# One weight transfer of 512 KB for q and k in place of two of 256 KB

## The chip, the cores and the metric

The kernel runs on the 8 cores of one Trainium2 chip. Every core runs the same program on its own 8 of the 64 batches. The metric is the time of the slowest core in microseconds (us), as the device reports it. Each core has a matrix engine (TensorE, PE in the profile, its weight loads PEld), a vector engine (VectorE, DVE), a scalar engine (ScalarE, ACT), GpSimd (POOL), and SyncE (SP), which issues most transfers. A transfer is cut into packets, one for each contiguous run, and the packets are shared out over 16 DMA engines. All arrays are float32.

## The reference, cut to what matters

Two layers in a row, on 64 batches of 64 positions and 256 channels. The first is cross attention with 16 heads of 16 channels, and an MLP; the second is a recurrent block. Only the start of the first layer is touched:

```
h   = concatenate([ctx, x], axis=1)            # 128 keys for each batch
q   = x @ q_w + q_b                            # 64 queries
kv  = h @ kv_w + kv_b                          # k and v, 256 channels each
att = softmax(mask(q . k / 16))                # by head
out = att . v, then @ out_w, + x, rmsnorm, MLP, + x
```

The recurrent block that follows (token mixing, projections, a scan over 64 steps, a gated norm, a feed-forward part) takes the larger part of the time and is the same in both kernels.

## The kernel before

Each core works on two groups of four batches. Channels lie on the 128 partitions, in two halves; the arrays `h_sb` (inputs), `w_sb` (weights) and the rest lie in SBUF. All projection weights with 256 input rows stand side by side in one DRAM array `W` of shape 128 x 2 x 4320, and in `w_sb` in the same layout: first index the partition, second the half, third the column. `W_COLS` gives the columns of each weight; q has columns 0 to 255, k 256 to 511, v 512 to 767, then o, w1 and the others. So for one partition and one half, q's columns are one run of 1 KB, and q's and k's together one run of 2 KB.

`W_PARTS` cuts this array into transfers, and `load_weights` (lines 375 to 377) issues one of them; each has a semaphore of its own in `ld_w`. Part 0 is q, part 4 is k, part 5 is v. ScalarE issues parts 0 and 4 as its first two instructions (lines 706 and 707) and then loads its activation table. SP issues all the others in a hand-written order, `SP_ORDER`: the inputs of group 0 (`h`), the mask, the vector of biases and scales (`vec`), v's weights (part 5), the start states, o's and w1's weights, and so on.

The work of every engine is an order written out by hand (`PE_ORDER`, `ACT_ORDER`, `DVE_ORDER`, `POOL_ORDER`); a piece waits for semaphores and then runs. PE begins with `0:q 0:k0 0:k1 0:sc0`: q's projection (line 445, 8 products of 256 columns), k's projection in two halves (line 470, 8 products of 512 columns), and the first scores (line 510). Ahead of q PE runs 17 products of ones (`WARM`, line 455), which compute nothing, and one more ahead of k0. At line 462 a piece waits for its weights:

```
if piece in ("q", "k0", "k1", "v0", "v1"):
    pe.wait_ge(ld_w[{"q": 0, "k": 4, "v": 5}[piece[0]]].sem, 16)
    wait(pe, h_in[g], g, 16)
```

ScalarE copies q with scale and bias out of PSUM (`qt`, line 735, which needs `vec` and `q_bias`), then the two halves of k (`kt`, line 744), and the scores wait for these.

Of the kernel before, what the change touches and what calls it, by code (L numbers as in the profile page):

```python
# [61 lines left out]
    W_COLS[_name] = (at, at + _n)  # L62
    at += _n
W_TOTAL = at
W_PARTS = (("q", "q"), ("o", "w1"), ("maa1", "Wo"), ("Wfk", "Wfv"), ("k", "k"), ("v", "v"))

# [82 lines left out]
def tokens(order):  # L151

    return [(int(p.split(":")[0]), p.split(":")[1]) for p in order.split()]
# [20 lines left out]
def build(nc, hT, maskT, stT, s0T, W, W2, MAA2, TD2, VEC, MATS, out):  # L174
# [3 lines left out]
    with ExitStack() as ctx:  # L178
# [139 lines left out]
        ld_vec, ld_mats, ld_w2, ld_small = (Event(n, 0) for n in ("vec_in", "mats_in", "w2_in", "small_in"))  # L318
        ld_w = [Event(f"weights_in{i}", 0) for i in range(len(W_PARTS))]
        fills, folded = Event("fills", 0), Event("folded", 0)  # L320
# [50 lines left out]
        def wait(eng, event, g, k):  # L371

            reach(eng, event.name, event.sem, g * event.n + k)

        def load_weights(eng, n):
            lo, hi = W_COLS[W_PARTS[n][0]][0], W_COLS[W_PARTS[n][1]][1]
            eng.dma_start(w_sb[:, :, lo:hi], W[:, :, lo:hi]).then_inc(ld_w[n].sem, 16)
# [3 lines left out]
        @block.sync  # L381
        def _(sp):

            def piece_of(g, piece):
                if piece == "h":
                    sp.dma_start(h_sb[:, g, :, :, :], hT[g, :, :, :, :]).then_inc(h_in[g].sem, 16)
                elif piece == "mask":

                    sp.wait_ge(blank.sem, 1)
                    sp.dma_start(mask_i[0:P:P // PAIRS, :, :, :].rearrange("p g b s -> p (g b s)"),  # L390
                                 maskT[:, :].rearrange("g t -> (g t)").partition_broadcast(PAIRS)).then_inc(mask_in.sem, 16)
                elif piece in ("row0", "row1"):
                    n = int(piece[-1])

                    wait(sp, row_made[n], g, 0)
                    sp.dma_start(st_sb[n][:, :, :], stT[g, :, 1 - n, :, :]).then_inc(st_in[n].sem, 16)
                elif piece == "s0":

                    sp.dma_start(s0_sb[:, g, :, :, :], s0T[g, :, :, :, :]).then_inc(s0_in[g].sem, 16)
                elif piece in ("store1", "store2"):  # L400
                    i = int(piece[-1])

                    wait(sp, fin_made[i], g, 1)
                    sp.dma_start(out[g, :, :, COLS[i]], x2[:, g, :, COLS[i]]).then_inc(out_done.sem, 16)
                elif piece == "loadx":
                    sp.dma_start(vec[:, :], VEC[:, :]).then_inc(ld_vec.sem, 16)
                elif piece == "loadv":
                    load_weights(sp, 5)
                elif piece == "loadc":
                    sp.dma_start(mats[:, :, :], MATS[:, :, :]).then_inc(ld_mats.sem, 16)  # L410
                elif piece == "loado":
                    load_weights(sp, 1)
                elif piece == "loadw":
                    sp.dma_start(w2_sb[:, :, :], W2[:, :, :]).then_inc(ld_w2.sem, 16)
                elif piece == "loadm":
                    sp.dma_start(maa2_sb[:, 0:MIX - 1, :], MAA2[:, 0:MIX - 1, :]).then_inc(ld_small.sem, 16)
                    for i in range(2):
                        sp.dma_start(maa2_sb[DM * i:DM * i + DM, MIX - 1, :], MAA2[0:DM, MIX - 1, :]).then_inc(ld_small.sem, 16)
                    sp.dma_start(td2_sb[0:DD, :], TD2[0:DD, :]).then_inc(ld_small.sem, 16)
                    sp.dma_start(td2_sb[DD:2 * DD, :], TD2[0:DD, :]).then_inc(ld_small.sem, 16)  # L420
                elif piece == "loadr":
                    load_weights(sp, 2)
                elif piece == "loadf":
                    load_weights(sp, 3)

            for g, piece in tokens(SP_ORDER):
                piece_of(g, piece)

            sp.wait_ge(out_done.sem, 16 * 2 * GROUPS)

        @block.tensor
        def _(pe):
# [24 lines left out]
            def piece_of(g, piece):  # L457
# [1 line left out]
                    pe.wait_ge(fills.sem, 1)  # L459
                    multiply_ones(WARM[g, piece], opened(*LENT[g, piece]) if (g, piece) in LENT else opened(g, OPENS[piece][0]))  # L460
                if piece in ("q", "k0", "k1", "v0", "v1"):
                    pe.wait_ge(ld_w[{"q": 0, "k": 4, "v": 5}[piece[0]]].sem, 16)
                    wait(pe, h_in[g], g, 16)
                if piece == "q":
                    project(opened(g, "q"), "q", [h_sb[:, g, k, :, S:KEYS] for k in range(HALVES)]).then_inc(filled_by(g, "q"), 1)
# [233 lines left out]
            for g, piece in tokens(PE_ORDER):  # L699
                piece_of(g, piece)  # L700

        @block.scalar
        def _(sc):
            fn = nc.scalar.activation
            loaded = [ROOTS]
            load_weights(sc, 0)
            load_weights(sc, 4)
            sc.preload_act_table_set(ROOTS)

            def inverse_root(to, of, eps, g, name, made):  # L710
# [563 lines left out]
```

## Time and profile before

| | |
|---|---|
| time, median of 3 runs | 180.01 us (179.68 to 180.17) |
| span of the profiled execution, first to last instruction, slowest core | 156.3 us |
| outside the span, against the median | 23.7 us |
| spans of the eight cores | 155.4 to 156.3 us |
| PE busy | 143.9 us, 92% of the span |
| q's weights: issue on ScalarE's queue, first packets | at 0.75 us, after 3.5 us |

The profile is one execution. It has its span; its own whole time is not listed, and the runs timed are others, so the 23.7 us are the median less the span. Times of a row are microseconds from the first instruction of the core. "DMA to landing" runs from the issue to the moment when the semaphore has its full count.

### The profile page before, as it was taken

How to read it: one execution, taken by the hardware profiler on the slowest of the kernel's cores; microseconds unless marked ns; L12 is line 12 of the kernel's file. 1: busy time of each engine (PE TensorE's matmuls, PEld its weight loads, DVE VectorE, ACT ScalarE, POOL GpSimd, SP SyncE). 2: the span in 40 equal slices, each digit the busy share in tenths (PEclk: the TensorE clock that was granted, in tenths of full speed). 3: DMA queues.
4: the chain of work that ended last, by engine and by line, in shares of the span. 5: the costliest groups of instructions: out<-in, count | busy, mean ns of one | idle time of the engine just before them, and what ended most of it. 6: DMA issues, size and time to landing. Idle time of an engine off the chain costs nothing.

```text
span 156.3 us, 2964 instructions; the slowest of 8 cores (155.4 to 156.3 us)
## 1 busy us (share of the span) xinstructions
PE 143.9 (92%) x1062; PEld 106.5 (68%) x1062; DVE 96.8 (62%) x212; ACT 96.6 (62%) x295; POOL 51.9 (33%) x53
## 2 busy tenths in 40 slices
PE   7997899999999999999999998869989798999890
PEld 2454687488888878788868756436645465699790
DVE  0011757247843533341619779999899999988952
ACT  3062999958999934948920686251341826899660
POOL 2000462702537200000006906099989826000000
PEclk9999999999999999999999999999999999999999
DMA  3899930005870000000000000000000000001102
GB/s 127 214 272 311 338 130 0 0 4 156 160 271 0 0 4 2 0 0 5 0 0 0 0 0 4 0 0 0 0 0 2 4 2 0 2 4 34 34 0 67
DMA packets 4726, 8.40 MB, mean 54 GB/s; under 512 B 1316, under 2 KB 3300, under 8 KB 4584
## 3 DMA queue, kind: packets, MB, share of 16 engines
q1 hardware_dynamic: 4168, 7.69, 16.2%
q10 hardware_dynamic: 544, 0.52, 1.3%
q8 instruction: 8, 0.13, 0.3%
q14 instruction: 6, 0.05, 0.1%
HBM read 7.69 MB, written 0.52 MB: 53 GB/s over the span
## 4 chain that ended last, share of the span: by engine, by line
PE 72%; ACT 10%; DVE 9%; issue 6%; POOL 1%; POOLq 1%; DVEq 0%; ACTq 0%
PE psum L445 23%; PE psum L563 9%; PE psum L455 6%; PE psum L524 5%; PE psum L470 4%; PE psum L477 4%; PE psum L510 3%; PE psum L646 3%; PE psum L536 3%; DVE st L1104 2%; PE psum L450 2%; PE psum L655 2%; ACT L724 2%; PE psum L594 1%; PE psum L582 1%
## 5 line engine op out<-in xcount | busy, mean ns | idle before, releaser
L1165 POOL TENSOR_TENSOR probs<-probs,rsum 128x512 f32<-128x512 f32 x16 | 16.5, 1041 | 34.3 <-DVE rsum L976 34.3
L757 ACT ACTIVATE probs<-psum,neg_max 128x128 f32<-128x128 f32 x64 | 22.8, 434 | 2.1 <-DVE neg_max L971 2.1
L1194 POOL TENSOR_TENSOR rs<-st,rr 128x512 f32<-128x512 f32 x16 | 20.0, 1274 | 8.7 <-DVE st L1104 8.2
L1175 POOL TENSOR_TENSOR xm<-tmp,xs 128x512 f32<-128x512 f32 x10 | 11.9, 1210 | 31.6 <-DVE tmp L1085 31.1
L1104 DVE TENSOR_TENSOR_SCAN st<-decay,psum 128x512 f32<-128x512 f32 x16 | 18.9, 1206 | 0.0
L757 ACT ACTIVATION_READ_ACCUMULATOR probs<-psum,neg_max 128x1 f32 x64 | 17.0, 274 | 0.0
L445 PE MATMUL psum<-xm,w_sb 128*128 128x256 f32 x64 | 16.0, 392 | 0.0
L455 PE MATMUL psum<-ones_bf 128*128 128x512 bf16 x42 | 12.9, 450 | 3.2 <-issue 1.3
L563 PE MATMUL psum<-hid,w_sb 128*128 128x256 f32 x64 | 15.3, 384 | 0.0
L445 PE MATMUL psum<-y,w_sb 128*128 128x256 f32 x64 | 15.1, 381 | 0.0
L445 PEld LDWEIGHTS psum<-xm,w_sb 128*128 128x128 f32 x64 | 11.5, 189 | 4.4 <-issue 1.9
L724 ACT ACT_TABLE_LOAD x11 | 14.1, 1283 | 0.2
L971 DVE TENSOR_REDUCE neg_max<-psum 128x4 f32<-128x512 f32 x16 | 10.3, 681 | 5.3 <-PE psum L514 5.3
L563 PEld LDWEIGHTS psum<-hid,w_sb 128*128 128x128 f32 x64 | 11.9, 190 | 2.2 <-issue 0.7
L445 PEld LDWEIGHTS psum<-y,w_sb 128*128 128x128 f32 x64 | 11.8, 190 | 1.6 <-issue 0.2
L455 PEld LDWEIGHTS psum<-ones_bf 128*128 128x128 bf16 x42 | 4.3, 112 | 10.5 <-issue 7.6
L1097 DVE TENSOR_TENSOR psum<-psum,kk 128x504 f32<-128x504 f32 x16 | 10.4, 678 | 0.5 <-ACT psum L856 0.5
L445 PE MATMUL psum<-hid,w_sb 128*128 128x128 f32 x64 | 8.4, 282 | 0.7 <-DVE hid L918 0.7
L524 PE MATMUL psum<-mats,probs 128*128 128x128 f32 x64 | 9.0, 275 | 0.0
L981 DVE COPY probs_t<-psum 128x512 f32<-128x512 f32 x8 | 5.4, 687 | 5.6 <-PE psum L536 3.9
L1085 DVE SCALAR_TENSOR_TENSOR tmp<-psum,vec,sx 128x256 f32<-128x256 f32 x16 | 6.8, 477 | 3.4 <-PE psum L594 3.4
L790 ACT ACTIVATE hid<-psum,vec 128x256 f32<-128x256 f32 x16 | 6.6, 475 | 3.4 <-PE psum L445 1.9
(136 smaller groups left out, 263.7 us busy)
## 6 DMA issues: line engine op xcount, KB each, us to landing
w_sb<-W SPq DMA_DIRECT2D x1, 1504.0 KB, 9.7
w_sb<-W SPq DMA_DIRECT2D x1, 1280.0 KB, 10.1
h_sb<-hT SPq DMA_DIRECT2D x2, 512.0 KB, 7.4
w_sb<-W SPq DMA_DIRECT2D x1, 1024.0 KB, 12.4
w_sb<-W SPq DMA_DIRECT2D x1, 768.0 KB, 13.5
w_sb<-W ACTq DMA_DIRECT2D x2, 256.0 KB, 6.3
maa_sb<-MAA SPq DMA_DIRECT2D x1, 512.0 KB, 3.4
out<-x SPq DMA_DIRECT2D x4, 128.0 KB, 2.1
```

The lines of the kernel that those rows point to most:

```text
L445: last = mm(to[:, n * width:(n + 1) * width], w(name, k, m * P, m * P + P), rhs[k], start=(k == 0), stop=(k == 1))
L455: mm(to, ones_bf[:, :], ones_bf[:, :].unsqueeze(1).broadcast_to([P, 4, P]), start=True, stop=True)
L524: last = nc.tensor.transpose(to[:, n * P:(n + 1) * P], probs[:, u % PROBS, n, :], mat("ident"))
L563: last = mm(to[:, m * T:(m + 1) * T], w2_sb[:, 2 * n + i, m * P:(m + 1) * P], hid[:, n % 2, i, :], start=(n == 0 and i == 0 and m == 0), s ...
L724: sc.preload_act_table_set(sets[0])
L757: last = fn(probs[:, u % PROBS, n, :], bank(g, f"s{u}")[:, n * P:(n + 1) * P], ACT.Exp, bias=neg_max[:, u % PROBS, n:n + 1], accum_out=sum ...
L971: nc.vector.tensor_reduce(neg_max[:, u % PROBS, :], bank(g, f"s{u}").rearrange("p (n k) -> p n k", n=4), AX.X, ALU.max, negate=True).then_ ...
L1097: tt(states(g, n)[:, :, 1:S], states(g, n)[:, :, 1:S], batches(flat(kk[g]))[:, :, 0:S - 1], ALU.mult).then_inc(kv_made.sem, 1)
L1104: nc.vector.tensor_tensor_scan(st[:, n % STATES, :], decay[g][:, :, :, :].rearrange("p h b s -> p (h b s)"), bank(g, f"b{n}"), 0.0, ALU.mu ...
L1165: tt(probs[:, u % PROBS, :, :], probs[:, u % PROBS, :, :], rsum[:, u % PROBS, :].unsqueeze(2).broadcast_to([P, 4, KEYS]), ALU.mult).then_i ...
L1175: tt(xm[:, k % XM, :, :].rearrange("p h (b s) -> p (h b) s", b=GB), tmp[:, k % TMP, :, :].rearrange("p h (b s) -> p (h b) s", b=GB), xs[0] ...
L1194: tt(rs[:, (RH * g + n) % RS, :], st[:, n % STATES, :], flat(rr[g]), ALU.mult).then_inc(rs_made.sem, 1)
```

## The change

Part 0 becomes q and k together, one transfer of 128 x 2 runs of 2 KB, with one semaphore. Part 4 (k) is gone, and v becomes part 4. ScalarE issues one transfer in place of two. PE's pieces q, k0 and k1 all wait for part 0. Where the data lie in `w_sb`, the number of bytes, and everything else are the same.

```
-W_PARTS = (("q", "q"), ("o", "w1"), ("maa1", "Wo"), ("Wfk", "Wfv"), ("k", "k"), ("v", "v"))
+W_PARTS = (("q", "k"), ("o", "w1"), ("maa1", "Wo"), ("Wfk", "Wfv"), ("v", "v"))
...
                 elif piece == "loadv":
-                    load_weights(sp, 5)
+                    load_weights(sp, 4)
...
                 if piece in ("q", "k0", "k1", "v0", "v1"):
-                    pe.wait_ge(ld_w[{"q": 0, "k": 4, "v": 5}[piece[0]]].sem, 16)
+                    pe.wait_ge(ld_w[{"q": 0, "k": 0, "v": 4}[piece[0]]].sem, 16)
                     wait(pe, h_in[g], g, 16)
...
             load_weights(sc, 0)
-            load_weights(sc, 4)
             sc.preload_act_table_set(ROOTS)
```

## Rows read from the trace of the kernel before

**Rows 1.** The page's first lines: the span, and TensorE's busy time.

```profile
span 156.3 us, 2964 instructions; the slowest of 8 cores (155.4 to 156.3 us)
PE 143.9 (92%) x1062; PEld 106.5 (68%) x1062; DVE 96.8 (62%) x212; ACT 96.6 (62%) x295; POOL 51.9 (33%) x53
```

**Rows 2.** The spans by core.

```profile
core 0: 156.3 us, clock 1.000
core 1: 155.4 us, clock 0.997
...
core 4: 155.7 us, clock 0.998
...
core 7: 156.2 us, clock 0.996
```

**Rows 3.** Core 0, the chain of work that ended last: start, length, what.

```profile
1.00 6.34 PE psum L455 x17
7.33 1.73 PE psum L445 x8
9.06 0.22 PE psum L455
9.28 3.45 PE psum L470 x8
...
12.81 0.70 ACT kt L744
```

**Rows 4.** Core 0, instructions in order of time: start, length, engine, line, count.

```profile
0.75 1.29 ACTq L377 DMA_DIRECT2D w_sb<-W  x2
...
5.67 0.15 PEld L455 LDWEIGHTS psum<-ones_bf 128*128 128x128 bf16 x1 [0.28 <-issue]
6.09 0.75 PEld L455 LDWEIGHTS psum<-ones_bf 128*128 128x128 bf16 x4 [0.27 <-issue]
...
6.96 1.70 PEld L445 LDWEIGHTS psum<-h_sb,w_sb 128*128 128x128 f32 x8
7.17 1.89 PE L445 MATMUL psum<-h_sb,w_sb 128*128 128x256 f32 x8
...
8.90 0.41 PEld L470 LDWEIGHTS psum<-h_sb,w_sb 128*128 128x128 f32 x2
...
9.31 1.93 ACT L735 ACTIVATE qt<-psum,q_bias,vec 128x256 f32<-128x256 f32 x4 [5.96 <-DVE minus_b L924]
```

**Rows 5.** Core 0, transfers issued by 1 us, then ScalarE's two: KB, median landing.

```profile
w_sb<-W ACTq DMA_DIRECT2D x1, 256.0 KB, 6.0
...
w_sb<-W ACTq DMA_DIRECT2D x2, 256.0 KB, 6.3
```

**Rows 6.** Core 7, the same two, and the start of q.

```profile
w_sb<-W ACTq DMA_DIRECT2D x1, 256.0 KB, 6.1
...
w_sb<-W ACTq DMA_DIRECT2D x2, 256.0 KB, 6.4
...
6.90 1.99 PE L445 MATMUL psum<-h_sb,w_sb 128*128 128x256 f32 x8 [0.25 <-DMA w_sb<-W]
```

**Rows 7.** Core 4, the start of q, and k's first weight load.

```profile
6.53 1.89 PE L445 MATMUL psum<-h_sb,w_sb 128*128 128x256 f32 x8
...
8.29 0.37 PEld L470 LDWEIGHTS psum<-h_sb,w_sb 128*128 128x128 f32 x2 [0.15 <-DMA w_sb<-W]
```

**Rows 8.** Core 1, the start of q.

```profile
6.18 1.89 PE L445 MATMUL psum<-h_sb,w_sb 128*128 128x256 f32 x8
```

**Rows 9.** Core 0, DMA from 3.0 to 3.5 us: packets, MB, share of 16 engines.

```profile
q1 hardware_dynamic: 44, 0.18, 93.2%
```

**Rows 10.** Core 0, DMA from 4 to 6 us and from 6 to 8 us.

```profile
q10 hardware_dynamic: 402, 0.39, 75.4%
q1 hardware_dynamic: 46, 0.04, 7.7%
...
q1 hardware_dynamic: 422, 0.32, 76.1%
q10 hardware_dynamic: 122, 0.11, 16.4%
```

More of the change, by code:

```diff
@@ L64 @@
 W_TOTAL = at
-W_PARTS = (("q", "q"), ("o", "w1"), ("maa1", "Wo"), ("Wfk", "Wfv"), ("k", "k"), ("v", "v"))
+W_PARTS = (("q", "k"), ("o", "w1"), ("maa1", "Wo"), ("Wfk", "Wfv"), ("v", "v"))
 V_COLS = {}
@@ L407, in piece_of @@
                 elif piece == "loadv":
-                    load_weights(sp, 5)
+                    load_weights(sp, 4)
                 elif piece == "loadc":
@@ L461, in piece_of @@
                 if piece in ("q", "k0", "k1", "v0", "v1"):
-                    pe.wait_ge(ld_w[{"q": 0, "k": 4, "v": 5}[piece[0]]].sem, 16)
+                    pe.wait_ge(ld_w[{"q": 0, "k": 0, "v": 4}[piece[0]]].sem, 16)
                     wait(pe, h_in[g], g, 16)
@@ L706, in _ @@
             load_weights(sc, 0)
-            load_weights(sc, 4)
             sc.preload_act_table_set(ROOTS)
```

## The prediction

> **What bounds the kernel now.** I read the page first. PE is busy for 143.9 of 156.3 us [rows 1], so a change of the first transfers can only count through the moment at which PE's real work starts. I then took the chain of work that ended last [rows 3]. In its first 13 us the reader sees no transfer at all: 17 products of ones, q's projection, one product of ones, k's projection, then ScalarE's copy of k. No piece of it is named as waiting for weights.
>
> Next I asked whether that start reaches the end. The spans by core [rows 2] and the start of q on four of them [rows 4, 6, 7, 8] give, span less start: core 0 156.3 - 7.17 = 149.1; core 1 155.4 - 6.18 = 149.2; core 4 155.7 - 6.53 = 149.2; core 7 156.2 - 6.90 = 149.3 us. So a core ends 149.1 to 149.3 us after its first q product, whatever happened before. The time is that of the latest core, so the whole question is: when does q start on the latest core, before and after?
>
> Two things set it. One is the 17 products of ones. Their weight loads stand 0.42 us apart up to 6.09 us on core 0, and the last four fit in 0.75 us [rows 4]. 512 columns in about 0.43 us are 1.2 GHz, and in half of that 2.4 GHz. PE was busy with ones all the time before the clock rose. On core 1 it rose early enough for q to start 1 us sooner [rows 8]. The other is the landing of q's weights. On core 0 they were issued at 0.75 and took 6.0 us [rows 4, 5]: landed at 6.75, when the ones still ran, and q's first weight load came at 6.96. Slack 0.2 us. Core 7 is the other kind. Issued at the same time, 6.1 us [rows 6]: landed at 6.85, and q's product there starts at 6.90 with a wait for this transfer. Core 7 is gated by q's weights and ends only 0.1 us ahead of core 0.
>
> k's weights: the median landing of the two transfers on core 0 is 6.3 us and one is 6.0, so the other took 6.6; issued half of 1.29 us behind the first, at 1.39, it landed at 8.0 [rows 4, 5]. k's first load came at 8.90 [rows 4], so 0.9 us of slack. On core 7 the same sum gives 6.7 us, landed at 8.1 [rows 6]. On core 4, where q started early, k did wait, for 0.15 us at 8.29 [rows 7]; that core is 0.6 us ahead of the latest one.
>
> **The change part by part.** *ScalarE issues one transfer fewer.* Its queue is free 0.64 us (half of 1.29 [rows 4]) sooner, and the table load behind it starts so much sooner. ScalarE's first piece is `qt` at 9.31, after 5.96 us of idle time [rows 4], so this is worth nothing on the path. Without that idle cover it would be worth 0.64 us.
>
> *k's own wait goes.* It is worth 0.15 us on core 4 and nothing on the latest core, where the load came 0.9 us early. Worth 0.
>
> *q now waits for 512 KB in place of 256 KB.* This is the term that counts. What the trace has not is a 2 KB packet, so I bound its landing from both sides. Not sooner than q's 256 KB alone: 6.75 on core 0, 6.85 on core 7. Sooner than that would buy core 0 nothing, as the ones run to 6.96; and core 7 would gain its last 0.25 us, which is not the latest core's time. Not later than k's landing now: 8.0 and 8.1, since the bytes are the same and the issue earlier.
>
> Between them I go by packets. From 3.0 to 3.5 us the engines moved only the 4 KB packets of the inputs: 93.2% of 16 engines times 0.5 us, 7.46 us for 44 packets, 170 ns each [rows 9]. From 4 to 6 us ScalarE's queue (q10) had 75.4% of 32 us for 402 packets of 1 KB, 60 ns each [rows 10]. A straight line between them gives 97 ns at 2 KB, an estimate. Each engine now carries 16 + 16 packets of 1 KB, 1.92 us; after it 16 of 2 KB, 1.55 us. Counted back from k, the landing is 0.37 us sooner: 7.6 on core 0, 7.7 on core 7. Counted forward from q, an engine has 16 x (97 - 60) = 0.59 us more to do: 7.35 and 7.45. I take the forward one. The tail of k's transfer (q10 has 122 of its packets after 6 us, beside 422 of SP's queue [rows 10]) is shared with the transfers behind, and a combined transfer has half the packets left to send through that crowd.
>
> The Trainium skill weighs in here. Its page "DMA: Bandwidth & Descriptors", section "Why small descriptors are slow (HBM only)", puts the loss of a packet at a fixed 3 cycles or so beside one cycle for every 32 bytes, 35 cycles for 1 KB and 67 for 2 KB, an estimate of 4% saved over the 512 KB. The rows say 1.55 against 1.92 us, 19%. By the page the landing would be about k's of today, near 8.0, and the time near the slow rival's below. The sum here goes by the rows.
>
> The sum: q starts 0.05 us behind the landing, as on core 7 now (6.85 to 6.90 [rows 6]). Core 0: 7.40, end 7.40 + 149.1 = 156.5 us. Core 7: 7.50, end 7.50 + 149.3 = 156.8 us. Latest now 156.3, so the span grows by 0.2 (if core 0 decides) to 0.5 us (if the latest-fed core does, as it must in that execution). What goes with it is the whole chain, q, k, the copies and the scores; nothing behind absorbs it, as the constant 149 us shows. The profiled span lies 23.7 us below the median of 180.01, and that part does not change. Which core is fed last, and by how much, differs between executions, so I take 0.4: 180.4 us.
>
> *Moved or renumbered.* v's transfer has the same place in SP's order and only another semaphore. `vec` and the mask now have fewer packets of ScalarE's queue ahead. They may land a little sooner, which is worth nothing: `qt` ends at 11.24 and `kt`'s second half starts at 12.81 [rows 3, 4], so ScalarE has time there. If `vec` were a microsecond later it would begin to cost.
>
> **The rivals.** *A (slower by over 0.3%): the combined transfer lands like k's today.* Place: PE's wait ahead of q. At 8.0 on core 0 and 8.1 on core 7 q would start at 8.05 and 8.15, ends 157.2 and 157.4; core 4 with k at 8.28 would start at 8.33 and end at 157.5. That is 0.9 to 1.2 us more, 181.1. It decides from a landing of 7.65 on core 7, where the loss is 0.3% (0.54 us). For it: q10 is down to 16.4% of the engines from 6 to 8 us [rows 10], so the end of a transfer on the last engine is not set by bytes; and the count back from k gives 7.6 to 7.7, right at the point. Against it: half the packets.
>
> *B (no difference at all): the ones still cover it.* If engines are held back by the number of packets and not by bytes, 256 packets of 2 KB land like 256 of 1 KB, at 6.75 to 6.85, and nothing moves: 180.0. For it: from 4 to 6 us q10 was nearly alone (7.7% for SP's queue) and had 75.4% of the engines [rows 10], so something other than the bytes paced it.
>
> *C (faster by over 0.3%): one landing fewer to wait for.* k lands 1.25 us behind q on core 0 (8.0 less 6.75). If in the timed executions k's wait is what holds the latest core, then the change takes up to this off: 178.8. It decides when k lands over 0.5 us later than PE has finished q, that is over 1.4 us later than in this trace on core 0. For it: core 4 waited 0.15 us [rows 7]. Against it: that wait was on an early core. The same page of the Trainium skill, section "Rules for kernel authors", asks to coalesce many small transfers into one large; taken as a gain here it would be this case. In the rows the two transfers overlap almost wholly, and the wait that remains is for more data.
>
> **How the numbers follow.** Within 0.3% is about what a measurement of this kernel can tell from no change. The likeliest case, landing between q's and 7.6, costs 0.1 to 0.5 us: 0.40 for it and 0.12 for B, both "same", 180.0 to 180.5. A, with the upper part of my estimate for core 7: 0.34, slower. C and chance differences in how early the clock rises: 0.14, faster. Same 0.52, slower 0.34, faster 0.14. The range goes from 179.7 (a little of C and the spread of the runs shown) to 181.1 (the end of A).
>
> **What the profile after would show.** One issue on ScalarE's queue of about 0.64 us, 272 packets on q10 in place of 544, the table load at about 1.4 us. Landing of the 512 KB on each core between 6.7 and 8.0, q's product within 0.1 us of it where that is after the ones. No wait of k's on any core. Span less start of q still 149.1 to 149.3 us. A 2 KB packet near 97 ns. The prediction is wrong if the landing is so early that the ones cover it everywhere, if it is over 7.7 on a core, or if the 149 us change, which would mean that something behind the start moved.

## The result, and the profile after

The first comparison gave 169.99 us as the median of four executions of the changed kernel (159.13 to 180.68) and 180.02 us for the kernel before (179.68 to 180.17, four executions), ratio 0.885 with an interval of 0.8805 to 0.8895. The repeated comparison gave 159.69 and 158.59 us, ratio 1.0064 (1.0043 to 1.0085): 0.64% slower.

Both kernels take either about 159 us or, in executions where two or more cores are granted a clock of about 0.83, about 180 us (7 of 23 executions of the kernel before in a later comparison, 2 of 4 of the changed kernel here), and the 0.885 sets the kernel before at 180 against the changed kernel at 159, an inference, as the clocks of its four executions are not listed. So the 0.885 is taken as no effect of the change (180.47 and 180.68 against 180.02 us would be 0.3% slower), and what is left to explain is the 0.64%.

The profiled execution of the changed kernel took 159.51 us. Its longest span is 157.7, so 1.8 us lie outside. These are the page's first lines and the spans by core:

```profile
span 157.7 us, 2963 instructions; the slowest of 8 cores (156.1 to 157.7 us)
PE 143.0 (91%) x1062; PEld 106.1 (67%) x1062; DVE 96.8 (61%) x212; ACT 96.7 (61%) x295; POOL 51.8 (33%) x53
```

```profile
core 0: 156.4 us, clock 0.999
core 1: 157.2 us, clock 1.000
core 2: 156.6 us, clock 1.000
core 3: 157.7 us, clock 0.999
core 4: 157.4 us, clock 0.997
```

Before, all cores lay between 155.4 and 156.3 [rows 1, 2]. Now cores 1, 3 and 4 (and 6, with 157.2) are late by about 1 us. The chain of work that ended last, on core 3, has what the chain of before [rows 3] did not have, a transfer at its head. The first line gives the shares of the stretch from 0 to 20 us, the others start, length and what:

```profile
by line: DMA w_sb<-W 38.3%; PE psum L470 17.2%; PE psum L510 11.7%; PE psum L445 10.0%; ACT probs L756 7.6%; DVE neg_max L970 3.5%; ACT kt L743 3.5%; issue 3.1%; PE psum L455 1.1%; PE psum L514 0.9%; ACTq L357 0.1%
...
0.75 7.65 DMA w_sb<-W
8.40 0.04 issue
8.45 1.99 PE psum L445 x8
```

The same core in order of time. One issue of 0.63 us stands where two took 1.29 [rows 4], the table load follows 0.6 us sooner, the ones end at 6.18, and PE then has nothing to do for 2.27 us:

```profile
0.75 0.63 ACTq L377 DMA_DIRECT2D w_sb<-W  x1
1.00 5.18 PE L455 MATMUL psum<-ones_bf 128*128 128x512 bf16 x17 [1.00 <-POOL ones_bf L1153]
1.41 1.28 ACT L707 ACT_TABLE_LOAD   x1 [1.41 <-PEq L1266]
8.45 1.99 PE L445 MATMUL psum<-h_sb,w_sb 128*128 128x256 f32 x8 [2.27 <-DMA w_sb<-W]
```

The start of q on core 1 is 7.91 us. On core 0 it is 7.13, as there the ones still cover the landing:

```profile
7.91 1.99 PE L445 MATMUL psum<-h_sb,w_sb 128*128 128x256 f32 x8 [0.17 <-DMA w_sb<-W]
```

```profile
7.13 1.89 PE L445 MATMUL psum<-h_sb,w_sb 128*128 128x256 f32 x8
```

Span less start: core 0 149.3, core 1 157.2 - 7.91 = 149.3, core 3 157.7 - 8.45 = 149.3 us; the other five lie between 149.1 and 149.3. The rest of the kernel is the same to 0.1 us. All of the loss is in the start of q.

The 512 KB landed 5.6 to 7.7 us behind their issue at 0.75, on core 3 the latest:

```profile
w_sb<-W ACTq DMA_DIRECT2D x1, 512.0 KB, 7.7
```

And this is ScalarE's queue on core 0 from 4 to 6 us, to be held beside the first line of [rows 10]:

```profile
q10 hardware_dynamic: 206, 0.40, 77.9%
```

77.9% of 32 us (two microseconds of 16 engines) over 206 packets is 121 ns for 2 KB, where 1 KB took 60. This stretch alone varies much by core: the same sum gives 96 to 173 ns on the eight cores now, and gave 54 to 82 ns for 1 KB before. The totals are steadier. Over the whole span q10 has 1.4% of the engines for 272 packets on core 0, and had 1.3% for 544; over all eight cores it is 1.2% to 1.5% now and was 1.2% to 1.6% before. Half the packets took the same engine time:

```profile
q10 hardware_dynamic: 272, 0.52, 1.4%
```

### The profile page after: what moved, and what is told of

It is laid out like the page before. It is cut to its first block, busy times and chain, and to the rows that moved or that the text cites. A ratio compares the mean times of both kernels' runs of the same rounds, so it can differ in the third digit from the quotient of the medians.

```text
span 157.7 us, 2963 instructions; the slowest of 8 cores (156.1 to 157.7 us)
## 1 busy us (share of the span) xinstructions
PE 143.0 (91%) x1062; PEld 106.1 (67%) x1062; DVE 96.8 (61%) x212; ACT 96.7 (61%) x295; POOL 51.8 (33%) x53
## 4 chain that ended last, share of the span: by engine, by line
PE 68%; ACT 10%; DVE 9%; issue 5%; DMA 5%; POOL 1%; POOLq 1%; DVEq 0%; ACTq 0%
PE psum L445 23%; PE psum L563 9%; DMA w_sb<-W 5%; PE psum L524 5%; PE psum L470 4%; PE psum L477 4%; PE psum L510 3%; PE psum L646 3%; PE psum L536 3%; DVE st L1103 2%; PE psum L455 2%; PE psum L450 2%; PE psum L655 2%; ACT L723 2%; PE psum L594 1%
## 5 line engine op out<-in xcount | busy, mean ns | idle before, releaser
L455 PE MATMUL psum<-ones_bf 128*128 128x512 bf16 x42 | 11.7, 417 | 3.2 <-issue 1.3
L734 ACT ACTIVATE qt<-psum,q_bias,vec 128x256 f32<-128x256 f32 x8 | 4.1, 691 | 7.9 <-PE psum L445 7.9
```

The source lines that it names most:

```text
L455: mm(to, ones_bf[:, :], ones_bf[:, :].unsqueeze(1).broadcast_to([P, 4, P]), start=True, stop=True)
```

## The experiments

All times are medians; "before" is the kernel before in the same comparison. e1 to e4, e5 to e8 and e9 to e12 are one comparison each.

**The changed kernel again (e1).** No edit.

> The changed kernel once more, beside the kernel before. Theory 1 (landing): in its undisturbed executions the time is the latest core's span plus 1.5 to 2.0 us, and a core's span is the start of q plus 149.2 us in both kernels. q starts with the landing of the 512 KB on the latest core (8.45 us in the profile after, 7.17 before), so the changed kernel takes 158.7 to 159.6 us and the kernel before, undisturbed, 158.0 to 158.4, which is 0.4% to 0.9% less. Theory 2 (outside the span): the change took about 20 us off what lies around the span, and the kernel before stays at 180 us in all of its executions with eight spans near 156 us.

Measured: ratio 1.0064 (1.0043 to 1.0085), 158.59 us before and 159.69 with the change. One execution of it took 809 us, with three cores at 807; it is left out. In its trace the ones on core 0 follow each other every 1.27 us or so in place of 0.42, at a granted clock of 1.000; the cause is not known. In the five others the longest span is 157.4 to 158.0, and the time is 1.8 to 1.9 us more. The kernel before at 158.59 us has a longest span of 156.8, again 1.8 us less. Theory 2 falls: nothing outside the span changed. Theory 1 holds with 0.64% in its 0.4% to 0.9%, though both times lie 0.1 to 0.2 us above those it gave.

**q waits for both of the old transfers (e2).** The kernel before with one more wait:

```
                     pe.wait_ge(ld_w[{"q": 0, "k": 4, "v": 5}[piece[0]]].sem, 16)
+                    if piece == "q":
+                        pe.wait_ge(ld_w[4].sem, 16)
```

> The kernel before, with its two transfers of 256 KB, but q waits for k's weights as well. Theory 1 (it is the wait for more data that costs): q starts on the latest core at k's landing, 8.0 to 8.5 us, the time is that of the changed kernel within 0.3% and 0.4% to 0.9% above the kernel before. Theory 2 (it is the one large transfer that lands late): k's landing stays near 8.0 and the loss is under 0.3%, with the changed kernel clearly above it.

Measured: 160.14 us, ratio 1.0099 (1.0079 to 1.012). The wait alone, with the old transfers, costs more than the change does: all six executions (159.87 to 160.66 us) lie above the five of e1 (159.25 to 159.83). On core 7 the second landing came late: the two took 6.8 us in the median, q started at 9.03 behind 2.54 us of idle time (the profile calls it "issue", as it does not see this wait), and the core's span was 158.3.

```profile
w_sb<-W ACTq DMA_DIRECT2D x2, 256.0 KB, 6.8
...
9.03 1.97 PE L445 MATMUL psum<-h_sb,w_sb 128*128 128x256 f32 x8 [2.54 <-issue]
```

So the mechanism is the wait for bytes that q doesn't need. That is theory 1: the time is that of the changed kernel within its 0.3% (0.28% above), and the loss is just over its 0.9%. The one transfer gives back about 0.35% of the 0.99%. The 0.64 us by which k's issue stands behind q's would be enough for that, but no run separates it.

**Two transfers with runs of 2 KB (e3).** The changed kernel's transfer cut by half of the input channels, with both counted on one semaphore:

```
-                    pe.wait_ge(ld_w[{"q": 0, "k": 0, "v": 4}[piece[0]]].sem, 16)
+                    pe.wait_ge(ld_w[{"q": 0, "k": 0, "v": 4}[piece[0]]].sem, 16 if piece[0] == "v" else 32)
...
-            load_weights(sc, 0)
+            for half in range(HALVES):
+                sc.dma_start(w_sb[:, half, 0:2 * C], W[:, half, 0:2 * C]).then_inc(ld_w[0].sem, 16)
```

> The changed kernel with the 512 KB cut in two transfers of 256 KB, one for each half of the input channels, both with runs of 2 KB; PE waits for both. If the count of transfers matters (a fixed cost for each), this is slower than the changed kernel by up to 0.6 us; if only bytes and packets matter, the second lands within 0.2 us of the 512 KB and the time is the same within 0.3%.

Measured: 159.70 us, ratio 1.0073 (1.0044 to 1.0101), the same as e1 within the intervals. The two issues together take 0.89 us in place of 0.63, and the latest q, on core 1, starts at 8.76 us, against 8.45 in the profile after and 8.80 on core 7 of e1:

```profile
0.74 0.89 ACTq L707 DMA_DIRECT2D w_sb<-W  x2
8.76 1.99 PE L445 MATMUL psum<-h_sb,w_sb 128*128 128x256 f32 x8 [1.95 <-DMA w_sb<-W]
```

The count of transfers carries no price that can be seen here.

**One transfer with runs of 1 KB (e4).** k's columns are moved to the other end of the array, so that q's and k's four runs per partition stand at one distance and don't touch; 288 unused columns are added, and other weights move with them:

```
-for _name, _n in (("q", C), ("k", C), ("v", C), ("o", C), ("w1", F), ("maa1", MIX * DM), ("td1", DD),
-                  ("Wr", C), ("Wk", C), ("Wv", C), ("Wg", C), ("Wo", C), ("Wfk", C), ("Wfr", C), ("Wfv", C)):
+for _name, _n in (("q", C), ("v", C), ("maa1", MIX * DM), ("td1", DD), ("Wr", C), ("Wk", C), ("Wv", C), ("Wg", C), ("Wo", C),
+                  ("gap", 288), ("k", C), ("o", C), ("w1", F), ("Wfk", C), ("Wfr", C), ("Wfv", C)):
...
-            load_weights(sc, 0)
+            sc.dma_start(*[t[:, :, :].rearrange("p h (a c) -> p (h a) c", a=2)[:, :, 0:C] for t in (w_sb, W)]).then_inc(ld_w[0].sem, 16)
```

> The changed kernel with one transfer of 512 KB in runs of 1 KB: k's columns lie in another place of the array, so that q's and k's runs do not touch; v's, the MLP's and the other weights only move (and 288 unused columns are added). If the size of a packet matters as estimated (97 ns at 2 KB against twice 60 ns), the landing is 0.3 to 0.6 us later than with 2 KB and the time 0.2% to 0.4% above the changed kernel. If not, the time is the same within 0.3%.

Measured: 159.43 us, ratio 1.0053 (1.0034 to 1.0072), the same as e1 or a little better. The landings are 5.8 to 7.9 us from the issue, against 5.6 to 7.7. The latest core is core 7, with q at 8.66:

```profile
8.66 1.99 PE L445 MATMUL psum<-h_sb,w_sb 128*128 128x256 f32 x8 [0.98 <-DMA w_sb<-W]
```

q10 on core 0 has 528 packets and 1.5% of the engines. The 0.2% to 0.4% that a 97 ns packet would have lost here don't show: runs of 2 KB bring nothing over runs of 1 KB.

**Holding back what stands behind (e5, e6, e7, e10).** SP waits before it issues v's weights, for the inputs (e5 on the kernel before, e6 and e10 on the changed one) or for k's weights (e7, on the kernel before):

```
                 elif piece == "loadv":
+                    sp.wait_ge(h_in[0].sem, 16)
                     load_weights(sp, 4)
```

> The kernel before, with SP waiting for the inputs of group 0 ahead of the issue of v's weights, so that v's and all later transfers stay out of the tail of q's and k's. If the tail is made by the crowd of SP's transfers (theory 1a), k's landing moves from 7.2 to 8.3 us to under 7.2 on most cores and q's to under 6.5; the time falls by at most 0.2%, since 17 products of ones still hold the latest core at 7.17. If the tail comes from slow packets of ScalarE's own queue (theory 1b), the landings stay. Either way later transfers are up to 2 us later, which costs nothing unless a weight is late for its projection.

> The changed kernel with the same hold. Theory 1a: the 512 KB land 0.5 to 1.5 us sooner (at 6 to 7.3 us), and most of the 0.64% loss comes back: within 0.3% of the kernel before. Theory 1b: the landing stays at 6.4 to 8.5 us and the loss stays at 0.5% to 0.8%.

> The kernel before, with v's weights and all that follows on SP's queue held until k's weights have landed: some 5 us later than now. If the gap of 9 us and more before v's projection (line 477, at 18.7 us) covers it, the time is the same within 0.3%; if one of the weights behind it (the MLP's, the constants, group 1's inputs) is then late, it is slower by up to 3 us (2%).

> The changed kernel with SP's transfers from v on held until the inputs have landed, on another chip. Its landings in the run e6 were 5.9 to 7.1 us from the issue, against 5.6 to 7.7 in the changed kernel. Theory 1a (the crowd of SP's transfers makes the tail): latest core 0.6 us sooner, so 0.2% to 0.4% above the kernel before in place of 0.64%. Theory 1b (the tail is the transfer's own): 0.5% to 0.8%.

The comparison of e5 to e8 gave no ratio, as the kernel before itself took 162.12 us in it, and the runs 162.29 (e5), 162.46 (e6), 163.05 (e7) and 162.19 (e8). The traces can still be read for the landings. In e5 k's weights landed 5.8 to 6.6 us behind their issue, against 5.8 to 6.9; in e6 the 512 KB took 6.0 to 7.1 us. In e7 what was held came too late: on cores 0, 1, 3 and 6 PE waited 1.1 to 2.6 us for it at places behind q and k (lines 497 and 525). Core 0:

```profile
PEld psum L497 <- DMA w_sb<-W: 2.6, 1, 2.6
```

e10, a repeat of e6 (on the same chip, not on another as its expectation has it): 159.50 us, ratio 1.0055 (1.0041 to 1.0069). The latest landing is 7.5 us from the issue and the latest q 8.24:

```profile
8.24 1.99 PE L446 MATMUL psum<-h_sb,w_sb 128*128 128x256 f32 x8 [1.91 <-DMA w_sb<-W]
```

The intervals of 1.0055 and 1.0064 overlap. What the hold brings, if anything, is within them; most of the loss stays. So the tail is mostly that of the inputs and weights themselves (theory 1b), as far as this hold can show it: v's weights are issued at 4.0 to 6.1 us in e10 in place of 2.6, and their packets can still meet the end of the 512 KB.

**q, k and v in one transfer (e9).** One step further:

```
-W_PARTS = (("q", "k"), ("o", "w1"), ("maa1", "Wo"), ("Wfk", "Wfv"), ("v", "v"))
+W_PARTS = (("q", "v"), ("o", "w1"), ("maa1", "Wo"), ("Wfk", "Wfv"))
```

SP no longer loads v, and v's projection waits for part 0 too.

> One step further in the same direction: q's, k's and v's weights in one transfer of 768 KB with runs of 3 KB, for which q waits. If the loss is the wait of q for bytes that it does not need (theory 1), the landing moves another 0.8 to 1.6 us back, to 8 to 10 us, and the time is 1.1% to 1.8% above the kernel before. If larger runs or fewer transfers help (theory 2), it is at most as slow as the changed kernel, 0.6%.

Measured: 162.91 us, ratio 1.028 (1.0254 to 1.0305). 768 KB landed 7.2 to 9.1 us from the issue, q started at 8.01 to 9.88. The direction is that of theory 1, and the size is more than its 1.1% to 1.8%. The later start alone, 9.88 us against 7.2, is 1.7%. The rest goes with TensorE's clock. On core 1 PE stood idle for 2.19 us, and then q's first six products took 2.62 us, where all eight take 1.99 elsewhere:

```profile
9.88 2.62 PE L445 MATMUL psum<-h_sb,w_sb 128*128 128x256 f32 x6 [2.19 <-DMA w_sb<-W]
```

The stretch from 8 to 14 us has a granted clock of 0.72 (the number before the DMA share; from 10 to 12 us it is 0.56), and the whole core one of 0.988:

```profile
8.00:14.00 6.00, 4.12 (x10) 3.01 (x11) 0.76 (x4) 0.51 (x2) 0.00 (x0) 0.72 0.96 283
```

```profile
core 1: 160.8 us, clock 0.988
```

Span less start is 150.9 us there and 150.9 to 151.0 on the three other cores with such a clock, and 149.3 on the four without: the lower clock cost another 1.6 us. Core 1's span is 4.5 us above the 156.3 of before, of which 2.7 are the later start and 1.8 the longer rest (150.9 against 149.1 on core 0 before).

**Fewer ones (e8, e11), and with the hold (e12).** On the kernel before:

```
-WARM = {(0, "q"): 17,
+WARM = {(0, "q"): 14,
```

> The kernel before with 14 products of ones ahead of q in place of 17. If q on the latest core is held by the ones (7.17 against a landing of 6.75 us), the latest core starts up to 0.3 us sooner and the time falls by 0 to 0.2%; the start is then the landing on every core. If the landing of q already decides in most executions, nothing changes (within 0.1%). A core whose clock rises at 6.1 us has q's first products at 1.2 GHz, which gives part of it back.

> The kernel before with 14 products of ones, on another chip. In the run e8 q started at 5.5 to 7.1 us, on four cores with a wait for its weights. Expected: 0 to 0.2% faster than the kernel before, as q's landing, up to 7.1 us, then holds the latest core.

> The kernel before with both: v and what follows held until the inputs have landed, and 14 products of ones. If the hold brings q's weights sooner on the latest core, this is 0.1% to 0.4% faster than the kernel before; if not, the same as e11.

Measured: e11 158.72 us, ratio 1.0009 (0.9999 to 1.002); e12 ratio 0.9999 (0.9984 to 1.0015), no gain and so "the same as e11"; e8 has no ratio. On the latest core of e11 q waits for its own 256 KB until 7.63, behind 14 ones which end at 6.24:

```profile
1.00 5.24 PE L455 MATMUL psum<-ones_bf 128*128 128x512 bf16 x14 [1.00 <-POOL ones_bf L1154]
7.63 1.99 PE L445 MATMUL psum<-h_sb,w_sb 128*128 128x256 f32 x8 [1.39 <-DMA w_sb<-W]
```

So the landing of q's own 256 KB varies as well: 6.1 us from the issue on the latest core of the kernel before [rows 6], 6.8 here. The ones (7.2 us) and a late landing thus hold the latest core of the kernel before by turns, and shortening the ones alone brings nothing. No version beat the kernel before.

## Why the prediction was wrong

**The step that failed first** is the sum's last one: "The profiled span lies 23.7 us below the median of 180.01, and that part does not change." Nothing of that size lies outside the span. It is 1.8 us (159.51 less 157.7 in the profile after). The profiled execution was not like those behind the median, and I took the difference between them for a fixed part. The runs that have both numbers show what lies outside: 156.8 and 158.59 us for the kernel before. The spans behind the median are not listed, so what set it apart is inferred. Made with 1.8 us, the same sum would have been 158.1 + 0.4 = 158.5, and the range would have stood at 157.8 to 159.2. The changed kernel's 159.7 lies above that too.

**Right:** that a core ends 149.1 to 149.3 us after its first q product. It held on every core of the profile after. **Right:** that k never waits any more, that q starts within 0.1 us of the landing where that comes after the ones, and one issue and 272 packets on q10. ScalarE's earlier queue, put at nothing, left no trace in the 149 us.

**Mis-sized: the landing of the 512 KB.** The prediction took 7.40 and 7.50 us for the start of q and 0.2 to 0.5 us for the loss. Measured were 8.45 on the latest core and 1.4 us between the two profiles, 1.1 us between the medians of the repeat. The landing at 8.40 is also the sign of being wrong that the prediction had named, "over 7.7 on a core". Two terms of the estimate failed. The straight line that gave "97 ns at 2 KB" should have given about 120: a 2 KB packet costs what two of 1 KB do (121 ns on core 0, the totals of all cores, and e4). Of the 0.37 us saved for each engine nothing came. And counting forward from q's landing on two cores took those two for the worst. The landing of the inputs alone moved between 3.1 and 5.4 us from core to core in both profiles, and not on the same cores: core 3 had 3.3 before and 5.4 after. The latest of eight decides, and in the profile before the ones at 7.17 hid this scatter.

One sum on the way was wrong too. Rival A is said to decide "from a landing of 7.65 on core 7", but with core 7's own 0.05 and 149.3 us a landing of 7.65 ends at 157.0, 0.7 us late; the 0.54 us are reached at 7.49. The estimate of 7.45 stood right at that point, so the slower case deserved more than 0.34.

**Rival A was the case**, the landing like k's of today: 8.0 to 8.3 with a loss of 0.9 to 1.2 us, at a chance of 0.34. The landing was 8.40 on the latest core and the loss 1.1 us. e2 shows its mechanism by itself. The Trainium skill's page "DMA: Bandwidth & Descriptors", section "Why small descriptors are slow (HBM only)", gives a fixed overhead of about 3 cycles for each packet, an estimate of 4% for the step from 1 to 2 KB. 2 KB for 121 ns against 1 KB for 60 agrees with so small a saving, and the sum by that rule was the better one. Rival B fails on the five cores that waited for the transfer. Rival C fails with e1 and e9: with fewer landings to wait for, both are slower than the kernel before. The same page's section "Rules for kernel authors" asks to coalesce many small transfers into one large; here one transfer in place of two gave nothing in e3 against e1 (1.0073 and 1.0064), and at most the 0.35% between e2 and e1.

What stays open: why one transfer loses 0.64% and a wait for both of the old ones 0.99%, and what sets on which core the transfers land late.

## What to carry to other kernels

Before joining two transfers, ask whether the first user already waits for its own, or nearly. A merged transfer is one semaphore, so the first user waits for all of it, and where the slowest of eight cores is timed, the latest landing of the eight counts. Before setting a profiled span against a median, check that time less span is the same in runs that list both; if it is many times what it is elsewhere (23.7 against 1.8 us here), profile and median are of different executions.

## What the runs showed of the hardware

Packets of 1 and 2 KB cost the same per byte, 60 and 121 ns of an engine on core 0 from 4 to 6 us; two transfers in place of one cost nothing that shows but 0.3 to 0.7 us more of issue (0.89 and 1.29 against 0.63). PE can lose its clock in a wait at the start: after 2.19 us of idle time on core 1 of e9 most of q ran at the lower level, and the core lost another 1.6 us. The length of the wait alone does not decide it. On core 2 of the same execution PE waited 2.40 us, with products of full speed after it, a granted clock of 1.00 and a span less start of 149.3:

```profile
8.88 1.99 PE L445 MATMUL psum<-h_sb,w_sb 128*128 128x256 f32 x8 [2.40 <-DMA w_sb<-W]
...
8.00:14.00 6.00, 5.12 (x17) 3.06 (x17) 0.76 (x4) 2.59 (x5) 0.00 (x0) 1.00 0.98 310
```

What differs is the moment: the four cores of e9 that lost their clock started q at 9.59 us or later, and every profiled core that started it by 9.03 had its eight products in 1.9 to 2.0 us, the one of e2 with 2.54 us of idle time among them. Why is not shown.
